# Another order of the work on four engines in a four-layer graph network

## The edit

The functions stay as they are; only the order in the lists of GpSimd, ScalarE, VectorE and TensorE changes. On GpSimd `load_adj` moves from the second step of the list to behind the split of tile 1 (`l0.low(1)`), and `load_adjtb` from the middle of layer 0 to behind `r1.root_pool(3)`. On VectorE `end.terms` moves from the end to behind `r3.statistics(0)`, and `end.combine` ahead of the last two normalizations; the masks of layer 3 come behind `l2.finish(3)`, some of them singly instead of in pairs. The diff cut to these places (ScalarE's list and the middle of VectorE's and TensorE's, reordered in the same way, are left out):

```diff
         @block.gpsimd
         def _(pool):
-            l0.set_parts(pool, 0); const.set_idle(pool); data.load_adj(pool); l0.set_parts(pool, 1); l0.values(pool, nc.gpsimd, 0)
-            l0.set_parts(pool, 2); l0.high(pool, nc.gpsimd, 1); l0.low(pool, nc.gpsimd, 1); l0.values(pool, nc.gpsimd, 1)
-            l0.high(pool, nc.gpsimd, 2); l0.low(pool, nc.gpsimd, 2); l0.set_parts(pool, 3); l0.values(pool, nc.gpsimd, 2)
-            l0.divide(pool, nc.gpsimd, 0); l0.residual(pool, nc.gpsimd, 0); l0.high(pool, nc.gpsimd, 3); data.load_adjtb(pool)
-            l0.low(pool, nc.gpsimd, 3); l0.divide(pool, nc.gpsimd, 1); l0.residual(pool, nc.gpsimd, 1)
-            l0.values(pool, nc.gpsimd, 3); l0.divide(pool, nc.gpsimd, 2); l0.residual(pool, nc.gpsimd, 2)
-            l0.residual(pool, nc.gpsimd, 3); l1.residual(pool, 0); r1.root_pool(pool, 0); l1.residual(pool, 1)
-            r1.root_pool(pool, 1); l1.residual(pool, 2); r1.root_pool(pool, 2); l1.residual(pool, 3); r2.root_pool(pool, 0)
-            r1.root_pool(pool, 3); r2.root_pool(pool, 1); r2.root_pool(pool, 2); l3.mask(pool, nc.gpsimd, 0, 0); l3.biased(pool, 0)
-            l3.mask(pool, nc.gpsimd, 0, 1); l3.mask(pool, nc.gpsimd, 1, 0); r2.root_pool(pool, 3); l3.mask(pool, nc.gpsimd, 1, 1)
-            l3.mask(pool, nc.gpsimd, 2, 0); l3.biased(pool, 1); l3.biased(pool, 2); l3.mask(pool, nc.gpsimd, 2, 1)
-            l3.biased(pool, 3); l3.mask(pool, nc.gpsimd, 3, 0); l3.mask(pool, nc.gpsimd, 3, 1)
+            const.set_idle(pool); l0.set_parts(pool, 0); l0.set_parts(pool, 1); l0.values(pool, nc.gpsimd, 0)
+            l0.high(pool, nc.gpsimd, 1); l0.low(pool, nc.gpsimd, 1); data.load_adj(pool); l0.values(pool, nc.gpsimd, 1)
+            l0.set_parts(pool, 2); l0.set_parts(pool, 3); l0.high(pool, nc.gpsimd, 2); l0.low(pool, nc.gpsimd, 2)
+            l0.divide(pool, nc.gpsimd, 0); l0.residual(pool, nc.gpsimd, 0); l0.high(pool, nc.gpsimd, 3)
+            l0.values(pool, nc.gpsimd, 2); l0.low(pool, nc.gpsimd, 3); l0.divide(pool, nc.gpsimd, 1); l0.values(pool, nc.gpsimd, 3)
+            l0.residual(pool, nc.gpsimd, 1); l0.divide(pool, nc.gpsimd, 2); l0.residual(pool, nc.gpsimd, 2)
+            l0.residual(pool, nc.gpsimd, 3); l1.residual(pool, 0); r1.root_pool(pool, 0); l1.residual(pool, 1); l1.residual(pool, 2)
+            r1.root_pool(pool, 1); r1.root_pool(pool, 2); l1.residual(pool, 3); r2.root_pool(pool, 0); r1.root_pool(pool, 3)
+            data.load_adjtb(pool); l3.biased(pool, 0); r2.root_pool(pool, 1); l3.biased(pool, 1); r2.root_pool(pool, 2)
+            l3.mask(pool, nc.gpsimd, 0, 0); l3.mask(pool, nc.gpsimd, 0, 1); l3.biased(pool, 2); l3.mask(pool, nc.gpsimd, 1, 0)
+            l3.mask(pool, nc.gpsimd, 1, 1); r2.root_pool(pool, 3); l3.biased(pool, 3); l3.mask(pool, nc.gpsimd, 2, 0)
+            l3.mask(pool, nc.gpsimd, 2, 1); l3.mask(pool, nc.gpsimd, 3, 0); l3.mask(pool, nc.gpsimd, 3, 1)
 
...
         @block.vector
         def _(dve):
...
-            r2.statistics(dve, 2); l2.values(dve, 3); r2.normalize(dve, 2); l3.mask(dve, nc.vector, 0, 2)
-            l3.mask(dve, nc.vector, 0, 3); l2.finish(dve, 3); r2.statistics(dve, 3); l3.divide(dve, 0, 0, 2); r2.normalize(dve, 3)
-            l3.mask(dve, nc.vector, 1, 2); l3.mask(dve, nc.vector, 1, 3); l3.finish(dve, 0, 0, 2); r3.statistics(dve, 0, 0, 2)
-            r3.normalize(dve, 0, 0, 2); l3.divide(dve, 1, 0, 2); l3.mask(dve, nc.vector, 2, 2); l3.mask(dve, nc.vector, 2, 3)
-            l3.finish(dve, 1, 0, 2); r3.statistics(dve, 1, 0, 2); l3.mask(dve, nc.vector, 3, 2); l3.mask(dve, nc.vector, 3, 3)
-            l3.divide(dve, 2, 0, 2); r3.normalize(dve, 1, 0, 2); l3.finish(dve, 2, 0, 2); r3.statistics(dve, 2, 0, 2)
-            l3.divide(dve, 3, 0, 1); l3.divide(dve, 3, 1, 2); r3.normalize(dve, 2, 0, 2); l3.finish(dve, 3, 0, 1)
-            l3.finish(dve, 3, 1, 2); r3.statistics(dve, 3, 0, 1); r3.statistics(dve, 3, 1, 2); r3.normalize(dve, 3, 0, 1)
-            r3.normalize(dve, 3, 1, 2); end.terms(dve); end.combine(dve); end.decide(dve)
...
+            l2.finish(dve, 1); r2.statistics(dve, 1); l2.finish(dve, 2); r2.normalize(dve, 1); l3.set_tiles(dve)
+            r2.statistics(dve, 2); l2.values(dve, 3); r2.normalize(dve, 2); l2.finish(dve, 3); r2.statistics(dve, 3)
+            l3.mask(dve, nc.vector, 0, 2); l3.mask(dve, nc.vector, 0, 3); l3.divide(dve, 0, 0, 2); l3.mask(dve, nc.vector, 1, 2)
+            r2.normalize(dve, 3); l3.mask(dve, nc.vector, 1, 3); l3.divide(dve, 1, 0, 2); l3.finish(dve, 0, 0, 2)
+            r3.statistics(dve, 0, 0, 2); end.terms(dve); l3.mask(dve, nc.vector, 2, 2); r3.normalize(dve, 0, 0, 2)
+            l3.mask(dve, nc.vector, 2, 3); l3.finish(dve, 1, 0, 2); l3.mask(dve, nc.vector, 3, 2); r3.statistics(dve, 1, 0, 2)
+            l3.mask(dve, nc.vector, 3, 3); l3.divide(dve, 2, 0, 2); r3.normalize(dve, 1, 0, 2); l3.finish(dve, 2, 0, 2)
+            r3.statistics(dve, 2, 0, 2); l3.divide(dve, 3, 0, 1); l3.divide(dve, 3, 1, 2); r3.normalize(dve, 2, 0, 2)
+            l3.finish(dve, 3, 0, 1); l3.finish(dve, 3, 1, 2); r3.statistics(dve, 3, 0, 1); r3.statistics(dve, 3, 1, 2)
+            end.combine(dve); r3.normalize(dve, 3, 0, 1); r3.normalize(dve, 3, 1, 2); end.decide(dve)
...
         @block.tensor
         def _(pe):
-            const.awake(pe, 0); const.product0(pe); const.awake(pe, 1); l0.hidden(pe, 0, 0); l0.hidden(pe, 0, 1)
-            l0.hidden(pe, 1, 0); l0.top_row(pe, 0); l0.top_column(pe, 0); const.awake(pe, 2); l0.hidden(pe, 1, 1)
-            l0.hidden(pe, 2, 0); l0.hidden(pe, 2, 1); l0.tiles(pe, 0, 0); const.awake(pe, 3); l0.top_row(pe, 1); const.awake(pe, 4)
...
+            const.awake(pe, 0); const.product0(pe); const.awake(pe, 2); l0.hidden(pe, 0, 0); l0.hidden(pe, 0, 1)
+            l0.hidden(pe, 1, 0); l0.top_row(pe, 0); const.awake(pe, 3); l0.top_column(pe, 0); const.awake(pe, 1); const.awake(pe, 4)
+            l0.hidden(pe, 1, 1); l0.hidden(pe, 2, 0); l0.hidden(pe, 2, 1); l0.tiles(pe, 0, 0); l0.top_row(pe, 1)
+            l0.top_column(pe, 1); l0.top_row(pe, 2); l0.scores(pe, 0, 0); l0.hidden(pe, 3, 0); l0.tiles(pe, 0, 1)
+            l0.scores(pe, 0, 1); l0.hidden(pe, 3, 1); l0.attend(pe, 0, 0); l0.scores(pe, 0, 2); l0.scores(pe, 0, 3)
...
```

More of the change, by code:

```diff
@@ L1216, in _ @@
             l0.copy_hidden(act, 2, 0); l0.copy_hidden(act, 2, 1); l0.copy_rows(act, 0, 0); l0.copy_shift(act, 1); l0.factors(act, 1)
-            l0.copy_rows(act, 0, 1); l0.copy_hidden(act, 3, 0); l2.check(act, 0); l0.bases(act, 1); l0.copy_shift(act, 2)
-            l0.copy_hidden(act, 3, 1); l0.factors(act, 2); l0.copy_rows(act, 1, 0); l0.copy_sums(act, 0, 0); l0.copy_rows(act, 1, 1)
-            l0.copy_turned(act, 0, 0); l0.copy_shift(act, 3); l0.copy_sums(act, 0, 1); l0.copy_rows(act, 2, 0); l0.bases(act, 2)
@@ L1220, in _ @@
[L1220 to L1242, removed]
+            l0.copy_hidden(act, 3, 0); l0.copy_rows(act, 0, 1); l0.copy_hidden(act, 3, 1); l0.bases(act, 1); l0.copy_shift(act, 2)
@@ new lines, in _ @@
+            l0.factors(act, 2); l0.copy_sums(act, 0, 0); l0.copy_rows(act, 1, 0); l0.copy_rows(act, 1, 1); l0.copy_shift(act, 3)
+            l0.copy_turned(act, 0, 0); l0.copy_sums(act, 0, 1); l0.copy_rows(act, 2, 0); l0.copy_turned(act, 0, 1)
+            l0.copy_sums(act, 1, 0); l2.check(act, 0); const.bounds(act); l0.factors(act, 3); l0.copy_turned(act, 1, 0)
+            l0.copy_sums(act, 1, 1); l2.check(act, 1); l0.bases(act, 2); l0.copy_rows(act, 2, 1); l2.check(act, 2)
+            l0.copy_turned(act, 1, 1); r0.root_act(act, 0); l0.bases(act, 3); l0.copy_rows(act, 3, 0); l2.check(act, 3)
@@ new lines, in _ @@
+            l0.copy_sums(act, 2, 0); l0.copy_rows(act, 3, 1); const.lengths(act); l0.copy_turned(act, 2, 0)
+            r0.normalize_act(act, 0); l0.copy_sums(act, 2, 1); const.sizes(act); l1.copy_xt(act, 0); r0.root_act(act, 1)
+            l0.copy_sums(act, 3, 0); l0.copy_turned(act, 2, 1); r0.normalize_act(act, 1); l1.column_exp(act, 0); l1.row_exp(act, 0)
+            l1.values_rest(act, 0); l1.copy_xt(act, 1); l0.copy_sums(act, 3, 1); r0.root_act(act, 2); l1.column_exp(act, 1)
+            r0.normalize_act(act, 2); l1.values_rest(act, 1); const.raised(act); l1.divide_rest(act, 0); l1.elu_exp(act, 0)
@@ new lines, in _ @@
+            l1.row_exp(act, 1); l1.copy_xt(act, 2); r0.root_act(act, 3); nc.scalar.preload_act_table_set("exp_and_others")
+            r0.normalize_act(act, 3); l1.column_exp(act, 2); l1.row_exp(act, 2); l1.copy_xt(act, 3); l1.divide_rest(act, 1)
+            l1.values_rest(act, 2); l1.elu_exp(act, 1); r1.normalize_act(act, 0); l1.divide_rest(act, 2); l1.column_exp(act, 3)
+            l1.elu_exp(act, 2); l2.copy_xt(act, 0); l1.values_rest(act, 3); l1.row_exp(act, 3); l2.tanh(act, 0)
+            r1.normalize_act(act, 1); l2.copy_xt(act, 1); l1.divide_rest(act, 3); l1.elu_exp(act, 3); r1.normalize_act(act, 2)
@@ new lines, in _ @@
+            l2.tanh(act, 1); l2.copy_xt(act, 2); r2.normalize_act(act, 0); l2.tanh(act, 2); l3.copy_xt(act, 0)
```

(95 more changed lines are left out.)

## The computation

```python
x = _layernorm(x + L0(x, adj))   # 8 heads: softmax over edges of leaky_relu(e1_i + e2_j), slope 0.2, times x @ W
x = _layernorm(x + L1(x, adj))   # 1 head of the same kind, then elu
x = _layernorm(x + L2(x, adj))   # relu of gated messages, one set of weights per value of adj
x = _layernorm(x + L3(x, adj))   # 4 heads of scaled dot-product attention, masked by adj > 0, times Wo, plus bo
```

## Baseline

| what | before |
|---|---|
| time, median of 3 runs (lowest to highest) | 131.16 us (131.0 to 132.02) |
| the profiled execution, its own time | 131.03 us |
| its span on the slowest core (all cores) | 127.1 us (124.0 to 127.1) |
| busy PE / DVE / ACT / POOL | 102.2 / 90.8 / 86.5 / 53.9 us |
| chain that ended last: PE, DVE, issue, ACT, POOL, DMA | 35, 22, 15, 9, 8, 7% |
| DMA issue to landing: adj, adjtb, xt (median of 4) | 9.5, 8.1, 9.6 us |

### Profiler output for the unedited kernel

One profiled execution on the slowest core, in us unless ns is written; L12 is line 12 of the kernel. 1 busy time (PEld: TensorE's weight loads), 2 busy tenths in 40 slices (PEclk: granted clock), 3 DMA queues, 4 the chain that ended last, 5 costly groups with the idle time before them and its releaser, 6 DMA issues.

```text
span 127.1 us, 2968 instructions; the slowest of 8 cores (124.0 to 127.1 us)
## 1 busy us (share of the span) xinstructions
PE 102.2 (80%) x1002; PEld 72.2 (57%) x1002; DVE 90.8 (71%) x325; ACT 86.5 (68%) x203; POOL 53.9 (42%) x79
## 2 busy tenths in 40 slices
PE   4934998999999997957967678999999999865300
PEld 1623775677566676636646557587677688534300
DVE  3100519998999999599798797772938728887980
ACT  4021358847789858999984855799898889956710
POOL 7000057916756433333247374237573049930000
PEclk9997569999999999999999999999999999999955
DMA  4998892000009000000000000000000000200330
GB/s 103 215 283 292 287 370 85 5 0 8 0 3 157 13 0 5 3 0 0 0 3 0 0 0 5 0 0 3 0 5 0 5 0 3 88 0 0 124 123 0
DMA packets 3568, 6.94 MB, mean 55 GB/s; under 512 B 353, under 2 KB 1249, under 8 KB 3426
## 3 DMA queue, kind: packets, MB, share of 16 engines
q1 hardware_dynamic: 2882, 5.19, 13.0%
q0 software_dynamic: 672, 1.57, 5.7%
...
## 4 chain that ended last, share of the span: by engine, by line
PE 35%; DVE 22%; issue 15%; ACT 9%; POOL 8%; DMA 7%; SPq 1%; DVEq 0%; ACTq 0%; POOLq 0%
DMA xt<-in_xt 7%; PE banks L581 4%; DVE stats L88 4%; DVE pp L557 3%; PE banks L417 3%; PE banks L546 3%; POOL pp L993 3%; DVE pp L993 2%; PE banks L683 2%; POOL xb L1060 2%; PE banks L528 2%; PE banks L746 2%; PE banks L857 2%; PE banks L207 2%; DVE moments L92 2%
## 5 line engine op out<-in xcount | busy, mean ns | idle before, releaser
L557 DVE SCALAR_TENSOR_TENSOR pp<-banks,floor,adjt 128x1024 f32<-128x1024 f32 x16 | 19.8, 1260 | 0.4 <-PE banks L546 0.4
L993 POOL TENSOR_TENSOR pp<-pp,adjtb 128x512 f32<-128x512 f32 x8 | 10.6, 1325 | 9.4 <-ACT pp L985 9.4
L128 ACT ACTIVATE rows<-rows,offset,rstd 128x128 f32<-128x128 f32 x24 | 10.5, 488 | 4.3 <-DVE offset L115 4.1
L993 DVE TENSOR_TENSOR pp<-pp,adjtb 128x512 f32<-128x512 f32 x8 | 9.4, 1204 | 4.1 <-ACT pp L985 4.1
L565 POOL TENSOR_TENSOR yv<-wh,yv 128x512 f32<-128x512 f32 x4 | 4.4, 1094 | 16.8 <-ACT yv L474 16.8
L88 DVE BATCH_NORM_STATS2 stats<-rows 128x6 f32<-128x128 f32 x48 | 10.4, 279 | 1.5 <-POOL rows L636 1.5
L423 ACT COPY wh<-banks 128x288 f32<-128x288 f32 x8 | 3.2, 399 | 12.1 <-PE banks L417 12.0
L417 PE MATMUL banks<-first,xt 128*128 128x144 f32 x32 | 8.0, 417 | 3.4 <-DMA xt<-in_xt 3.4
L985 ACT ACTIVATE pp<-banks,nobound 128x512 f32<-128x512 f32 x16 | 10.1, 688 | 0.2 <-PE banks L974 0.2
L832 PE MATMUL banks<-w2b,xt 128*128 128x256 f32 x32 | 7.8, 387 | 2.9 <-ACT xt L818 1.8
L417 PEld LDWEIGHTS banks<-first,xt 128*128 128x128 f32 x32 | 7.0, 294 | 5.0 <-DMA xt<-in_xt 3.8
...
## 6 DMA issues: line engine op xcount, KB each, us to landing
...
```

The lines of the kernel that those rows point to most:

```text
L128: ins = self.nc.scalar.activation(self.rows[:, a, :], self.rows[:, a, :], ACT.Identity, bias=self.offset[:, a:a + 1], scale=self.rstd[:, a ...
L557: self.nc.vector.scalar_tensor_tensor(self.pp[:, g], self.S[g % 2][:, :].rearrange("p (h n) -> p h n", n=N), self.floor[:, n:n + 1], self. ...
L993: ops.tensor_tensor(self.pp[n % 2][:, h], self.pp[n % 2][:, h], self.data.adjtb[:, tile(n), :].rearrange("p g n -> p (g n)"), ALU.mult).th ...
```

## Timing with the edit

New time over old: 0.946, so faster.

| what | before | after |
|---|---|---|
| time, median (lowest to highest), 4 runs each | 131.08 us (130.48 to 132.02) | 124.19 us (123.26 to 124.92) |
| ratio, 95% interval | | 0.946 (0.935 to 0.957) |
| the profiled execution, its own time | 131.03 us | 124.92 us |
| its span on the slowest core (all cores) | 127.1 us (124.0 to 127.1) | 120.3 us (118.1 to 120.3) |
| busy PE / DVE / ACT / POOL (core 6 before, core 5 after) | 102.2 / 90.8 / 86.5 / 53.9 us | 100.0 / 89.2 / 86.1 / 52.1 us |

A forecast was written before the change was run, and what follows sets the result against it. The prediction took the opening as bound by arriving data, with the verdict setting the end. Its sum was 131.2 - 2.0 (opening) - 1.6 (verdict) + 0.7 (last layer) = 128.3 us, range 125.8 to 131.0 us.

The forecast's parts named there:

- the opening: TensorE's idle wait for the second node tile: sending the converted adjacency later gives back at most 3.43 us, counted 2.0 us.
- The verdict: VectorE's steps after the last normalization, 2.60 us: moving terms and combination earlier leaves only the flag, counted 1.6 us gained.
- The last layer: GpSimd's last-tile power now follows a mask: mask and queueing cost about 1.2 us, about half hidden, charged 0.7 us.
- The way to slower, a late bf16 copy: Adjacency load before the last layer's masks lands some 3 us late; with other costs 133.3 us; slower by over 1%: 0.08.

## Looking back

### Why the prediction was wrong: the opening was worth 5 us and not 2

**Main cause.** The converted 1 MB adjacency, sent at 1.59 us from GpSimd (the third step of its list), took room on the DMA engines from the node tiles that TensorE needs first. With that load alone sent later the kernel took 126.71 us instead of 131.81 us, a ratio of 0.961 (0.954 to 0.969); with the whole change but this load put back to the start it took 129.66 us instead of 124.19 us, a ratio of 0.982 instead of 0.946. Both show some 5 us for the one move. The node tiles land after 5.5 us (median, from issue) where it was 9.6 us, while the DMA engines move about as many bytes per us as before: from 5 to 9 us 1.09 MB before, 0.87 MB of it for the converted load and 0.22 MB for SyncE's loads, and 1.07 MB after, all of it for SyncE's. The Trainium skill states on the page "DMA: Bandwidth & Descriptors", section "Queues, rings and completion order", that each DMA engine takes turns between the queues that have work for it. By that rule a load on GpSimd's queue takes its turns from SyncE's loads. The trace agrees: in those 4 us the two queues moved 111 and 117 packets, but the converted load's were four times as large (7.8 KB against 1.9 KB). The second node tile, asked for at 1.64 us, landed at 10.88 us, beside the converted load at 11.05 us.

**The failed step: "the 3.43 us are the most that this wait can give back; ... I count 2.0 us".** The prediction took TensorE's wait for the second node tile as the most that the opening could gain, and counted 2.0 us of it. The direction and the place were right, the size was not. VectorE's first weights of layer 0, the mark where the opening ends, start 5.15 us earlier (17.80 to 12.65 us, median of the cores), above the stated ceiling. The wait had a second price behind it: TensorE, idle for 1.8 to 4.4 us, then worked at a lower granted clock (0.50 from 13 to 17 us on the slowest core, which is the lower level of 1.2 GHz), and the chain from the second tile's first product to the first weights took 6.9 to 8.35 us. At the upper level, 2.4 GHz, the old order does that chain in 5.67 us, as three cores showed when idle products filled most of the wait. A median start of the second tile's products near 10.2 us before makes the split an estimate: 17.8 - 10.2 - 5.67 = 1.9 us for the clock, and 3.2 us for the data. Core by core the chain was 1.2 to 2.7 us longer than 5.67 us. The low clock stood in the page's slices; the sum left it out. The discount from 3.43 to 2.0 us was wrong as well. The transfer that the first weights themselves need, the first tile of `adjt`, landed at 10.5 to 12.0 us before, over 5 us ahead of them, and they waited for TensorE. And layer 0 follows its first weights at a fixed distance (28.2 us to the end of its last weights before, on each core, and 28.1 us after on seven of the eight), so the earlier start was kept.

**The verdict, forecast at 1.6 of 2.60 us.** Moving VectorE's verdict steps off the end was right in kind, and the forecast a little small. The flag ends 0.06 us behind the last normalization instead of 2.52 us, and the span keeps 2.1 us of it, since the last store, which on the slowest core landed 0.6 us ahead of the flag before (123.69 us), now lands 1.9 us behind it (119.06 us). With this move added to the load's, the time fell by another 1.5 us, from 126.71 to 125.19 us, a size that is soft, as the intervals of the two ratios overlap a little.

**The last layer, forecast to lose 0.7 us.** The forecast held that GpSimd's power for the last tile, now behind a mask, would come about 1.2 us later, and that about half of the loss would be hidden. The delay came nearly so: measured from the first weights, that power ends at 77.0 us instead of 75.9 us, and VectorE's next step of that normalization ends 0.7 us later. But little of it reached the end. The four layers, from the first weights to the last normalization, take 102.65 us where they took 102.5 us: a loss of 0.15 us (one core, held up for 1.7 us in layer 0, left out). VectorE's masks did become cheaper, from 9.4 to 6.0 us in all, but it then waits for TensorE and ScalarE instead (4.1 and 3.9 us ahead of two divisions), so this time was not on the path. On every core after, TensorE is busy without a hole from 82.5 to 100 us. The third layer's last sum ends 69.8 us behind the first weights instead of 72.7 us, but in part this is only the order: two masks that stood ahead of it (2.72 us) now stand behind it. Why the last layer takes the lead back was not isolated. All the remaining shifts, measured as the distance from the two moves to the whole change, are worth 1.0 us by the medians (125.19 to 124.19 us) and about 0.1 us by the ratios (0.947 to 0.946), within the intervals of both. The measured terms add up: 131.1 - 5.15 - 2.1 + 0.15 = 124.0 us, against 124.19 us.

**The way to slower, a late bf16 copy, did not come about.** The forecast allowed it 8.29 us. On the slowest core it was asked for at 72.24 us, and took 7.2 us; the first mask started at 82.39 us, 10.15 us behind the request, released by ScalarE's exponentials and not by the load.
